# Rows handed to the experts as fp16 halves and turned by transposing DMAs, in a kernel of two attention and two feed-forward layers

## The edit

The second norm goes to a fp32 tile `nf`; ScalarE and VectorE write its high and low halves as fp16 rows (`h1_at`, 1,024 bytes a row as before). A transposing DMA makes `hr` of them (`turn_rows`), in place of two TensorE transposes; the router's product comes one tile later, and that of the last tile moves to the next stage (`router_last`). The scattered rows in `xs_d` are the fp16 halves, and the expert stage loads them by transposing DMAs from DRAM, four tiles ahead, into a ring of six tiles. Its two TensorE transposes and the split by ScalarE and VectorE are gone.

```diff
-    xs_d = dram("xs_d", (NT * P, D))
+    xs_d = dram("xs_d", (NT * P, 2 * D), F16)
...
-        h1_last = per("h1_last", [P, NB - 24, D])
+        h1_last = per("h1_last", [P, NB - 24, 2 * D], F16)
 
         def h1_at(t):
 
             if t >= 24:
                 return h1_last[:, t - 24, :]
             n = KEPT + t // 4
-            return wm[:, n % 3, n // 3, :, :].rearrange("p l n -> p (l n)").bitcast(F32)[:, t % 4 * D:(t % 4 + 1) * D]
+            return wm[:, n % 3, n // 3, :, :].rearrange("p l n -> p (l n)")[:, t % 4 * 2 * D:(t % 4 + 1) * 2 * D]
 
         hr = per("hr", [P, 2, 2, C, P], F16)
-        zeros = per("zeros", [P, 2, D])
+        zeros = per("zeros", [P, 2, 2 * D], F16)
+        wrp = per("wrp", [P, 2, C, E], F16)
...
-        s_first = sem("s_first")
+        s_first = sems("s_first", 2)
+        first16 = first[:, :, :].bitcast(F16).rearrange("p i (l c n) -> p i l c n", l=2, c=C)
...
+                    def turn_rows(t):
+                        if 0 <= t < NB:
+                            sp.wait_ge(s_h1l, t + 1)
+                            if t >= 2:
+                                sp.wait_ge(s_h1Tst[t % 2], 16 * (t // 2))
+                                sp.wait_ge(s_lg, t - 1)
+                            sp.dma_start_transpose(hr[:, t % 2, :, :, :].rearrange("p l c n -> p (l c) n"), h1_at(t)
+                                                   ).then_inc(s_h1t[t % 2], 16)
+
                     def store_h1T(t):
-                        if 0 <= t < NB:
-                            sp.wait_ge(s_h1l, t + 1)
+                        if 0 <= t < NB - 1:
+                            sp.wait_ge(s_h1t[t % 2], 16 * (t // 2 + 1))
                             sp.dma_start(h1T_d[t, :, :], hr[:, t % 2, :, :, :]).then_inc(s_h1Tst[t % 2], 16)
...
                         store_h1T(t - 3)
+                        turn_rows(t - 2)
...
-                            V.tensor_scalar(h1_at(t), x1[:, t % 2, :], mv[:, k, 1, 0:1], rs[:, k, 1, 1:2],
+                            if t >= 2:
+                                dve.wait_ge(s_h1e, t - 1)
+                            V.tensor_scalar(nf[:, t % 2, :], x1[:, t % 2, :], mv[:, k, 1, 0:1], rs[:, k, 1, 1:2],
...
-                            V.scalar_tensor_tensor(hr[:, t % 2, LO, :, :], Mv, XS, hr[:, t % 2, HI, :, :], ALU.mult,
+                            V.scalar_tensor_tensor(h1_at(t)[:, D:2 * D], nf[:, t % 2, :], XS, h1_at(t)[:, 0:D], ALU.mult,
                                                    ALU.subtract).then_inc(s_h1l, 1)
...
-                            act.wait_ge(s_h1t, t + 1)
-                            if t >= 2:
-                                act.wait_ge(s_h1Tst[t % 2], 16 * (t // 2))
-                                act.wait_ge(s_lg, t - 1)
-                            A.mul(hr[:, t % 2, HI, :, :], Mv, XS).then_inc(s_h1e, 1)
+                            act.wait_ge(s_h1, t + 1)
+                            A.mul(h1_at(t)[:, 0:D], nf[:, t % 2, :], XS).then_inc(s_h1e, 1)
...
-                        router(t - 3)
+                        router(t - 4)
...
-                    def second_rows(t):
-                        if 0 <= t < NB:
-                            pe.wait_ge(s_h1, t + 1)
-                            if t >= 1:
-                                pe.wait_ge(s_h1l, t)
-                                pe.wait_ge(s_lo, t)
-                            for c in range(C):
-                                last = nc.tensor.transpose(Mv[:, c, :], h1_at(t)[:, c * P:(c + 1) * P], ident[:, :])
-                            last.then_inc(s_h1t, 1)
-
                     def router(t):
-                        if 0 <= t < NB:
+                        if 0 <= t < NB - 1:
                             if t == 0:
                                 pe.wait_ge(s_wr, 18)
-                            pe.wait_ge(s_h1l, t + 1)
+                            pe.wait_ge(s_h1t[t % 2], 16 * (t // 2 + 1))
+                            if t >= 1:
+                                pe.wait_ge(s_lo, t)
...
-                        second_rows(t - 2)
                         scores_turned(t + 1, 0)
                         value_rows(t)
                         shifts(t + 1, 1)
                         scores_turned(t + 1, 1)
-                        router(t - 2)
+                        router(t - 3)
...
+                        if t == -2:
+                            sp.wait_ge(s_h1t[1], 16 * (NB // 2))
+                            sp.dma_start(h1T_d[NB - 1, :, :], hr[:, 1, :, :, :]).then_inc(s_h1Tst[1], 16)
...
-                                sp.dma_start(first[:, i, :], xs_d[i * P:(i + 1) * P, :]).then_inc(s_first, 16)
+                                sp.dma_start_transpose(first16[:, i, :, :, :].rearrange("p l c n -> p (l c) n"),
+                                                       xs_d[i * P:(i + 1) * P, :]).then_inc(s_first[i], 16)
...
+                                if t == 0 and h == 0 and kind == 0 and i == 1:
+                                    router_last()
                             last.then_inc(s_up, 1)
+
+                    def router_last():
+
+                        pe.wait_ge(s_h1t[1], 16 * (NB // 2))
+                        for i, (xp, wp) in enumerate(PARTS):
+                            for c in range(C):
+                                made = nc.tensor.matmul(Y[0][:, 0:E], hr[:, 1, xp, c, :], wrp[:, wp, c, :],
+                                                        start=i == 0 and c == 0, stop=i == 2 and c == C - 1)
+                        made.then_inc(s_lg, 1)
 
                     def down(t, j):
                         if t >= 0:
                             pe.wait_ge(s_fl, 2 * t + 2)
                             if t >= 1:
                                 pe.wait_ge(s_ad, 2 * t - 1 + j)
+                            elif j == 0:
+                                pe.wait_ge(s_lo, NB)
...
+                    act.wait_ge(s_lg, NB)
+                    nc.scalar.mul(logits[:, NB - 1, :], Y[0][:, 0:E], 1.0 / (16.0 * XS * WS)).then_inc(s_lo, 1)
...
+                        dve.wait_ge(s_lo, NB)
...
-            xe = sb("xe", [P, 4, D])
-            xT = sb("xT", [P, 2, 2, C, P], F16)
+            NXT = 6
+            xT = sb("xT", [P, NXT, 2, C, P], F16)
...
+            rows_at = lambda t: first16[:, t, :, :, :] if t < 2 else xT[:, t % NXT, :, :, :]
+            rows_in = lambda t: (s_first[t], 16) if t < 2 else (s_xe[t % NXT], 16 * ((t - 2) // NXT + 1))
...
-                                sp.wait_ge(s_xt, t + 1)
-                            sp.dma_start(xe[:, t % 4, :], xs_d[(t + 4) * P:(t + 5) * P, :]).then_inc(s_xe[t % 4], 16)
+                            if t >= 4:
+                                sp.wait_ge(s_u, t - 1)
+                            sp.dma_start_transpose(rows_at(t + 4).rearrange("p l c n -> p (l c) n"),
+                                                   xs_d[(t + 4) * P:(t + 5) * P, :]).then_inc(rows_in(t + 4)[0], 16)
...
-                    def input_rows(t):
-                        if t < NE:
-                            if t < 2:
-                                pe.wait_ge(s_first, 32)
-                            else:
-                                pe.wait_ge(s_xe[t % 4], 16 * ((t - 2) // 4 + 1))
-                            rows = first[:, t, :] if t < 2 else xe[:, t % 4, :]
-                            if t >= 1:
-                                pe.wait_ge(s_xte, t)
-                            for c in range(C):
-                                last = nc.tensor.transpose(XT[:, c, :], rows[:, c * P:(c + 1) * P], ident[:, :])
-                            last.then_inc(s_xt, 1)
...
-                            pe.wait_ge(s_xte, t + 1)
+                            pe.wait_ge(*rows_in(t))
                             if t >= 2:
                                 pe.wait_ge(s_sl4, t - 1)
-                            product(Ge[t % 2][:, :], xT[:, t % 2, :, :, :], 0, e, C, H).then_inc(s_g, 1)
-                        input_rows(t + 1)
+                            product(Ge[t % 2][:, :], rows_at(t), 0, e, C, H).then_inc(s_g, 1)
                         if t < NE:
                             if t >= 2:
                                 pe.wait_ge(s_he, t - 1)
-                            product(Ue[t % 2][:, :], xT[:, t % 2, :, :, :], 1, e, C, H).then_inc(s_u, 1)
+                            product(Ue[t % 2][:, :], rows_at(t), 1, e, C, H).then_inc(s_u, 1)
...
-                        if t + 1 < NE:
-                            act.wait_ge(s_xt, t + 2)
-                            if t >= 1:
-                                act.wait_ge(s_u, t)
-                            nc.scalar.mul(xT[:, (t + 1) % 2, HI, :, :], XT, XS).then_inc(s_xh4, 1)
...
-                            dve.wait_ge(s_xh4, t + 2)
-                            STT(xT[:, (t + 1) % 2, LO, :, :], XT, XS, xT[:, (t + 1) % 2, HI, :, :],
-                                ALU.mult, ALU.subtract).then_inc(s_xte, 1)
```

(42 more changed lines are left out.)

## What the kernel has to compute

```python
    x = x + _L0_xattn_ref(_layernorm(x), ctx_1024, ctx_1024)
    x = x + _L0_ffn_ref(_layernorm(x), Wr, rb, W1, W2, W3, Ws1, Ws2, Ws3)
    x = x + _L1_xattn_ref(_layernorm(x), ctx_1024, ...)
    x = x + _L1_ffn_ref(_layernorm(x), ...)

def _L0_ffn_ref(x, Wr, rb, W1, W2, W3, Ws1, Ws2, Ws3):
    logits = einsum('bsd,de->bse', x, Wr) * SCALE
    _, idx = top_k(logits + rb, 2)
    w = softmax(take_along_axis(logits, idx))
    h = einsum('bsd,edh->bseh', x, W1) * silu(einsum('bsd,edh->bseh', x, W3))
    out = (einsum('bseh,ehd->bsed', h, W2) * w_full).sum over experts
    hs = einsum('bsd,dh->bsh', x, Ws1) * silu(einsum('bsd,dh->bsh', x, Ws3))
    return out + einsum('bsh,hd->bsd', hs, Ws2)
```

## The kernel as it stood

| | |
|---|---|
| median device time of 3 runs | 1034.27 us (1031.96 to 1034.97) |
| span of the profiled execution | 1030.3 us, mean granted TensorE clock 0.982 |
| TensorE matmul busy | 948.0 us, 92% |
| VectorE busy | 690.7 us, 67% |
| ScalarE busy | 535.1 us, 52% |
| GpSimd busy | 568.0 us, 55% |
| stages, from the span's start | attention to 211 us, shared expert and routing to 349 us, experts to about 690 us, second attention and last layer to the end |

### One profiled run, no edit

The page is one execution under the profiler, slowest core; times in us unless marked ns, Lnnn a source line. Parts: engine busy times, 40 slices in busy tenths (PEclk is TensorE's granted clock), DMA queues, the critical chain, the costliest instruction groups (busy, mean ns, idle before and its releaser), DMA issues. The chain is left out here.

```text
span 1030.3 us, 26101 instructions
## 1 busy us (share of the span) xinstructions
PE 948.0 (92%) x9026; PEld 742.8 (72%) x9026; DVE 690.7 (67%) x1618; ACT 535.1 (52%) x1076; POOL 568.0 (55%) x715
## 2 busy tenths in 40 slices
PE   4878888778999899999999999949999999999998
PEld 3656666557888566666666666638989988898897
DVE  5879889858777444444565655468999965556554
ACT  4878888633555233333333333345445437677674
POOL 6878888404775379999999952066566301100000
PEclk9999999989999999999999999969999999999999
DMA  4587666276998565654445465434444212111110
GB/s 123 159 196 173 164 168 155 84 285 209 361 334 294 155 210 173 213 182 161 96 114 126 109 134 125 96 102 130 147 144 141 91 35 79 42 60 44 41 52 32
DMA packets 172869, 147.85 MB, mean 143 GB/s; under 512 B 83952, under 2 KB 156880, under 8 KB 170960
## 3 DMA queue, kind: packets, MB, share of 16 engines
q1 hardware_dynamic: 163520, 111.60, 38.6%
q0 software_dynamic: 9232, 34.67, 10.1%
HBM read 80.03 MB, written 48.10 MB: 124 GB/s over the span
## 5 line engine op out<-in xcount | busy, mean ns | idle before, releaser
L1090 PE MATMUL Ge<-wm,xT 128*128 x426 | 104.2, 381 | 1.9 <-DVE xT L1195 1.0
L1090 PE MATMUL Ye<-wm,hT 128*128 x852 | 104.8, 273 | 0.2 <-DVE hT L1187 0.2
L1090 PE MATMUL Ue<-wm,xT 128*128 x426 | 104.4, 382 | 0.0
L1090 PEld LDWEIGHTS Ye<-wm,hT 128*128 128x128 f16 x852 | 83.2, 98 | 24.1 <-issue 0.5
L1951 ACT ACTIVATE gf<-H,bup,wdesc 128x256 f32<-128x256 f32 x128 | 71.8, 564 | 53.7 <-DVE g L1924 33.0
L1980 PE MATMUL H<-T6s,wm 128*128 128x256 f16 x768 | 94.0, 273 | 2.6 <-PEq L1389 1.6
L392 DVE TENSOR_REDUCE nmx<-S 128x8 bf16<-128x1024 f32 x64 | 78.3, 1224 | 25.5 <-PE S L550 22.6
L1992 PE MATMUL Y<-wm,g 128*128 128x256 f16 x768 | 93.8, 273 | 1.1 <-DVE g L1924 1.1
L1422 POOL DMA_INDIRECT yg<-ys_d,slot x64 | 66.0, 1031 | 48.3 <-DMA ys_d<-ye 30.9
L1924 DVE SCALAR_TENSOR_TENSOR g<-gf,g 128x512 f16<-128x512 f32 x64 | 44.3, 692 | 71.3 <-ACT g L1956 71.3
L1158 ACT ACTIVATE sg<-Ge 128x512 f32<-128x512 f32 x71 | 42.4, 597 | 79.5 <-PE Ge L1090 79.5
(11 more groups left out here) (292 smaller groups left out, 2423.9 us busy)
## 6 DMA issues: line engine op xcount, KB each, us to landing
stage<-in_L_ffn_W_dram SPq DMA_DIRECT2D x24, 512.0 KB, 7.2
xs_d<-zeros SPq DMA_DIRECT2D x36, 256.0 KB, 3.8
ys_d<-ye SPq DMA_DIRECT2D x71, 128.0 KB, 2.0
xe<-xs_d SPq DMA_DIRECT2D x69, 128.0 KB, 2.5
bw<-in_L_ffn_up_weights_dram POOLq DMA_DIRECT2D x7, 1024.0 KB, 6.6
bw<-_L_ffn_down_weights_dram POOLq DMA_DIRECT2D x7, 1024.0 KB, 5.2
xb<-in_x_dram SPq DMA_DIRECT2D x16, 256.0 KB, 3.1
cb<-in_ctx_dram SPq DMA_DIRECT2D x16, 256.0 KB, 3.6
```

What stands on the lines that cost most here:

```text
L1090: last = nc.tensor.matmul(bank, left[:, xp, c, :], wm[:, kind, bass.ds(e, 1), wp, c * width:(c + 1) * width], start=i == 0 and c == 0, sto ...
```

## Expected

VectorE and TensorE were taken to pace the attention stage, TensorE the expert stage, with GpSimd's first folding as a limit; 1 + 1 + 2 - 1 + 13.6, about 17 us less, gave 1017 us, 8 times in 10 within 1005 to 1029.

## On the chip

New time over old: 1.0052, so slower.

The changed kernel takes 1038.05 us (median of 5, 1037.55 to 1040.69) against 1034.27 us before (median of 5 too). The ratio is 1.0052, 95% interval 1.004 to 1.0065. Measured again beside the experiments it was 1.0070 (1.0051 to 1.0089). It is slower, where a gain of 1.6% was forecast. The span of the profiled execution went from 1030.3 to 1037.1 us.

What follows compares the result with a forecast made beforehand.

Steps and rivals of the forecast that it cites:

- What the removed transposes are worth: Expert stage: TensorE never idle, so two transposes per tile leaving it free 26.99 us, 14.77 before 524 us and 12.22 after.
- The meeting at tile 34: TensorE needs GpSimd's first folding, done at 506.6 us; about 2 of 13.4 us gained are kept, slower clock may cost 1.
- The turning DMAs: Expert row loads asked for four tiles ahead should be hidden, since one of twice the size lands in 3.1 us.
- strongest rival: Dearer turning DMAs make each of 71 tiles wait over 0.6 us, some 43 us, ending near 1050 us; slower: 0.08.
- The attention stage: VectorE's norm and low half stay, so transposes leaving TensorE are mostly off the path; 1 us gained for a shorter tail.
- The change-over to the experts: Between attention and expert stages: 1 us gained, as TensorE has only about 4.6 us of idle time to lose.
- Behind the meeting: Expert stage after tile 34's wait: the remaining 13.6 us are kept if later meetings with GpSimd have room.

## Looking back

### Why the prediction was wrong

The main cause: the DMAs that transpose rows on the way (turning DMAs) made GpSimd late with combining the last layer's weights (the folding), and TensorE waits for that folding at tile 34 of the expert stage, so all it had gained up to there was dropped and GpSimd's lateness was added. With these meetings (the tiles at which TensorE or VectorE waits for GpSimd) put off by 4 to 5 tiles and nothing else, the kernel took 0.9994 times the time before, against 1.0052 and 1.0070 for the change as it is. With the meetings put off and every new turning DMA replaced by a copy of the same bytes, it took 1018.67 us, 13.9 us under the 1032.59 us before. Step by step:

**What the removed transposes are worth: mis-sized.** The prediction took 27 us from their busy time. But the durations overlap those of the next matmuls. The two transposes are booked 0.38 us long, yet the next product starts 0.22 us after they start. Doing them twice in the kernel before added 14.8 us over 71 tiles, 0.21 us each, so all of them are worth about 15 us. Removing them agrees: from tile to tile the time fell from 4.55 to 4.34 us (tiles 6 to 31) and from 4.12 to 3.90 us (where a DMA turns the hidden rows). The Trainium skill, "TensorE: Matmul & The Clock Gate", section "Step-by-step: what each phase is for", has the rule: the drain of one matmul overlaps the fill of the next. The trace agrees, with 0.38 against 0.22 us.

**The meeting at tile 34: right in kind, wrong in what was held fixed.** The prediction said that GpSimd's end of the first folding, 506.6 us, would set the time there and eat all but 2 us of the gain before it. It did set the time, but at 518.8 us. From tile 34 to 35 it took 16.3 us against 5.8 us before: 6.6 us of waiting and the lower clock behind it, worth some 4 us and not 1. The prediction treated GpSimd's time as a constant of the kernel, though it starts with loads that share the DMA engines with what the change adds. Of the 12.1 us that the folding was late, 4.8 us were a later first weight load and 7.0 us a longer wait for the weights.

**The turning DMAs: not hidden.** The prediction took the 3.1 us at which a turning DMA of twice the size, the median of the whole kernel, lands, and it is right for calm stretches: behind 500 us the new row loads land after 2.7 us. At the start of the expert stage GpSimd loads over 5 MB, and there the new row loads landed after 12.3 us (the plain ones before: 3.1 us). TensorE stood still for rows at tile 5 (4.5 us, and some 4 us at a lower clock behind it; about 6 us lost), and the first folding began 23.7 us after the first weight load in place of 16.7 us. With the rows copied and not turned it began after 18.0 us, and the kernel took 1.0023 times the time before. The prediction had named dearer turning DMAs as its strongest rival, but priced them as a wait in each of 71 tiles; TensorE waited for rows in one, and the larger cost, at tile 34, came by way of GpSimd. Measured a second time, the changed kernel lost time at the same place by a store of expert results that held back VectorE for 6.0 us.

**The attention stage: wrong sign.** The prediction allowed 1 us of gain for a shorter tail, and said that of VectorE's work nothing goes away, the norm and its low half having only other operands. With these operands the two instructions take 0.57 us more a tile (norm 0.40 to 0.56 us, low half 0.42 to 0.83 us; no run shows why), and VectorE was busy 49.08 of 50 us in place of 44.98. So the steady tiles got shorter by 0.07 us only, from 5.62 to 5.55 us. The tail got longer: from the residual addition of the last tile to the first product of the next stage it took 7.8 us against 6.2 us before, and 6.7 us with the halves copied and not turned. The rest of the 4.6 us by which the stage ended later, 3.0 us net, was lost in single tiles around 55 to 65 us and 82 to 91 us, which took 10.7 and 8.9 us (before: 9.5 and 5.6 us). There the DMA engines were nearly or fully booked, but they were so before too (share 1.06 in 45 to 60 us and 0.90 in 80 to 90 us, before 1.04 and 0.88), and with the copies the first of the two tiles took 10.7 us as well, the second 7.0 us. With the halves copied the stage ended at 212.3 us in place of 215.6 us, and the kernel took 1.0020 times the time before. Single profiles of the changed kernel differ by 2 us at that point, so the size of this term is less sure than the others.

**The change-over to the experts: near nothing.** The prediction allowed 1 us; from the first product of the shared stage to the first hidden rows of the experts the profiles have 144.4 us before and 144.2 us after.

**Behind the meeting: mechanism right, size wrong.** The part kept after tile 34 was forecast from the same busy time, 13.6 us, and measured 6.1 us between tiles 35 and 70. No later meeting with GpSimd made TensorE wait, and the size was off mainly because the transposes were mis-sized: 35 tiles at 0.22 us are 7.7 us. Most of the other 1.6 us is missing behind tile 51, where tiles gained 0.15 us on average; no run explains that.

The account of the profiles, 6.8 us: attention stage and change-over +4.4, tiles 0 to 34 -1.1 (about 7 gained, about 6 lost at tile 5), tile 34 to 35 +10.5, tiles 35 to 70 -6.1, the rest -0.9.

What stays open: whether it is the number of packets or the turning itself that makes the transfers dear, since no run here changed the one without the other; and which transfer delayed which in the attention stage. No run put the meetings off in the kernel before; its trace shows no wait of TensorE for GpSimd there, so nothing to gain by it, but that is a reading and not a run.

### What to carry to other kernels

Where a second engine's long chain must be done by a given tile, price a change by that chain: its start, and the loads that its start waits for, before the time of the engine that is busy. Take what a removed matmul is worth from start to start, not from its duration. An instruction that stays but gets other operands may not keep its time, and on an engine close to full that matters. A turning DMA must be priced in the busiest stretch that it will meet, by its share of the DMA engines, and not by its landing time in a calm one.

### What the runs showed of the hardware that was not expected

A turning DMA of 128 KB has many small packets. The change adds 103 of them (71 in place of plain row loads, 32 in the attention stage), and the packets under 512 B rose from 83952 to 138848. With the 71 row loads copied they were 101360, with the 32 of the attention stage copied 121952: 528 for each turning DMA in both cases. In 400 to 500 us, with no hidden rows turned by DMA, the issuing queue moved (queue: packets, MB, share of 16 engines) before:

```profile
q1 hardware_dynamic: 8132, 7.49, 24.0%
```

and after, with 24 of the row loads turned:

```profile
q1 hardware_dynamic: 18720, 7.80, 36.4%
```

The Trainium skill, "DMA: Bandwidth & Descriptors", section "Why small descriptors are slow (HBM only)", names a fixed overhead for each packet, for transfers with the chip's memory, as the row loads are. The shares above point the same way, but no run here separates it from the turning.

After 6.6 us of idle time TensorE's granted clock fell to its lower level and TensorE worked at it for some 8 us, so that 6.6 us of waiting cost 10.5 us. After the 4.5 us of idle time at tile 5 it fell too (0.57 in 383 to 387 us), and the next two products took 2.27 and 2.39 us in place of 1.46 us each.
